# Graph attention and a ternary FFN on one core: key blocks of nine chunks, normalisation with an accumulator, earlier thresholds and output slabs

## The edit

- Key blocks hold nine chunks of 128 keys in place of eight: 11 blocks in place of 13.
- The load of b1 signals a semaphore of its own; ScalarE no longer waits for it before stage 1.
- VectorE's normalisation has an accumulator output, `unit`, that nothing reads.
- The matmul that sums |W| over partitions moves into turn 8, ahead of the second value product, with its result in other columns; thresholds, signs and the first ternary slabs move into turn 9.
- ScalarE splits output slabs 6 and 7 in turn 8 in place of turn 9, and TensorE's output parts of slab 6 follow those of bank 2.
- The merge of mask tile 0 moves into turn 0, ahead of the second half of `project_out`.

```diff
-CPI = 8
+CPI = 9
-COMPARED = (range(0, 3), range(3, 6), range(6, 8))
+COMPARED = (range(0, 3), range(3, 6), range(6, 9))
...
-                        sp.dma_start(b1c[:], b1).then_inc(const_in, 16)
+                        sp.dma_start(b1c[:], b1).then_inc(b1_in, 16)
...
-            eng.wait_ge(const_in, 32)
+            eng.wait_ge(const_in, 16)
...
                 if i == TURNS - 1:
-                    split_out(6)
+                    eng.wait_ge(gsum_all, 2)
+                    signs(0, 0, 0)
                 exp(p, 0)
                 exp(p, 1)
                 turn(f, 4)
...
                 if i == TURNS - 1:
-                    split_out(7)
-                    eng.wait_ge(gsum_all, 2)
-                    signs(0, 0, 0)
+                    signs(0, 0, 1)
...
                 if i == PAIRS:
                     split_out(5)
+                    split_out(6)
...
+                if i == PAIRS:
+                    split_out(7)
                 project_out(i, 1)
...
-            signs(0, 0, 1)
             signs(1, 1, 0)
...
-                    dve.wait_ge(const_in, 32)
+                    dve.wait_ge(b1_in, 16)
...
-                        if k % 2 == 0:
+                        if k in (2, 4):
                             make_mask(k // 2)
...
-                    v.tensor_scalar(probs[:, k], probs[:, k], sm[:, 1, k:k + 1], None, ALU.mult).then_inc(normed, 1)
+                    v.tensor_scalar(probs[:, k], probs[:, k], sm[:, 1, k:k + 1], None, ALU.mult, ALU.add,
+                                    accum_out=unit[:, k:k + 1]).then_inc(normed, 1)
...
                 if i == TURNS - 1:
                     thresholds()
+                    ternary(0, 0, 0)
...
+                if i == TURNS - 1:
+                    ternary(0, 0, 1)
...
                 if i == 0:
                     split_pair(0)
+                    make_mask(0)
...
-            ternary(0, 0, 0)
-            ternary(0, 0, 1)
...
                 wait(pe, pv_summed, p * 2 - 1 + h)
+                if p == PAIRS - 2 and h == 1:
+                    pe.wait_ge(gsum_made, 1)
+                    t_.matmul(bank[BANK_GSUM][:, N:N + 2], ones[:], gsum[:], start=True, stop=True).then_inc(gsum_all, 1)
...
             last = PAIRS - 1
-            for y in range(2):
-                out_part(y, (6,))
-            pe.wait_ge(gsum_made, 1)
-            pe.wait_ge(pv_summed, 2 * PAIRS - 2)
-            t_.matmul(bank[BANK_GSUM][:, 0:2], ones[:], gsum[:], start=True, stop=True).then_inc(gsum_all, 1)
             out_part(2, range(4))
             turn(last, 4)
             turn(last, 5)
             out_part(2, range(4, 7))
-            out_part(3, range(3))
+            for y in range(2):
+                out_part(y, (6,))
             pv(last, 0)
             pv(last, 1)
-            out_part(3, range(3, 7))
-            out_part(4, range(2))
+            out_part(3, range(7))
...
-            out_part(4, range(2, KO))
+            out_part(4, range(KO))
```

More of the change, by code:

```diff
@@ L129, in gnn_ffn_kernel @@
         sm = sb("sm", [P, 3, 6], F32, early)
+        unit = sb("unit", [P, 6], F32, early)
         ew = sb("ew", [P, ETYPES], F32, early)
@@ L215, in gnn_ffn_kernel @@
         h2_made = [sem(f"h2_made{n}") for n in range(NT)]
-        b1_max, b1_all = sem("b1_max"), sem("b1_all")
+        b1_in, b1_max, b1_all = sem("b1_in"), sem("b1_max"), sem("b1_all")
         ffn_in = [[sem(f"ffn_in{m}{u}") for u in range(2)] for m in range(2)]
@@ L919, in thresholds, with ternary @@
                 dve.wait_ge(gsum_all, 1)
-                step(v.tensor_scalar(gsum[:], bank[BANK_GSUM][:, 0:2], 1.0 / (F * D), None, ALU.mult))
+                step(v.tensor_scalar(gsum[:], bank[BANK_GSUM][:, N:N + 2], 1.0 / (F * D), None, ALU.mult))
                 v.tensor_scalar(thr[:], gsum[:], EPS, 0.5, ALU.add, ALU.mult).then_inc(gsum_all, 1)
+            def ternary(t, u, m):
+                dve.wait_ge(sgn_made, t * 2 + m + 1)
+                if m == 0:
+                    wait(dve, hid_done, t - 1)
+                else:
+                    wait(dve, y_step, t - 1)
+                v.scalar_tensor_tensor(out=tern[:, m, u], in0=stream[:, 2 * m + u], scalar=thr[:, m:m + 1],
+                                       in1=sgn[:, m, u], op0=ALU.is_gt, op1=ALU.min).then_inc(tern_made, 1)
             def stage2(i):
@@ L964, in _ @@
                 stage2(i)
[L966 to L975, removed]
             def residual(k):
```

## The computation

```python
def layer(x, src, dst, etype, ...):            # x: 384 x 1024, 12672 edges, 16 heads of 64
    h = layernorm(x)
    q, k, v = (h @ w.T + b for w, b in ((wq, bq), (wk, bk), (wv, bv)))
    q2, k2, v2 = (a @ w.T + b for ...)         # a second projection of each, wiq, wik, wiv
    mask = full((384, 384), -inf); mask[src, dst] = softplus(ew)[etype - 1]   # last edge wins
    # diagonal: w[3] where unset
    attn = softmax(q2 @ k2.T / 8 + mask)
    x = x + (attn @ v2) @ wo.T + bo
    h = layernorm(x)
    t1, t2 = ternary(W1), ternary(W2)          # clip(round(W / (mean|W| + 1e-5)), -1, 1)
    return x + relu(h @ t1.T + b1) @ t2.T + b2 # W1: 4096 x 1024, W2: 1024 x 4096
```

## The kernel as it stood

| | |
|---|---|
| span of the profiled execution | 545.1 us |
| its own time | 547.18 us |
| median of 3 timed runs | 550.35 us |
| TensorE busy | 479.0 us (88%) |
| VectorE busy | 355.5 us (65%) |
| ScalarE busy | 318.3 us (58%) |
| GpSimd busy | 197.6 us (36%) |
| mean granted clock of TensorE | 0.964 |

### One profiled run, no edit

One profiled execution on the slowest core, in us unless ns is written; L12 is line 12 of the kernel. 1 busy time (PEld: TensorE's weight loads), 2 busy tenths in 40 slices (PEclk: granted clock), 3 DMA queues, 4 the chain that ended last, 5 costly groups with the idle time before them and its releaser, 6 DMA issues.

```text
span 545.1 us, 8109 instructions
## 1 busy us (share of the span) xinstructions
PE 479.0 (88%) x2611; PEld 367.7 (67%) x2611; DVE 355.5 (65%) x746; ACT 318.3 (58%) x547; POOL 197.6 (36%) x171
## 2 busy tenths in 40 slices
PE   0989799999996288898889887988999999999992
PEld 0989799998885186787778665875555555555551
DVE  4586656566653587778777884686756756556552
ACT  7354687667764156666776662417575665665741
POOL 4778577666677245535354521100110100000001
PEclk9999899999999588999899998999999999999998
DMA  8984999989892835253535152203566565665613
GB/s 280 369 281 161 395 390 351 327 308 356 330 362 98 325 119 192 84 188 117 192 126 204 60 190 117 87 29 122 191 225 194 192 219 191 206 206 184 222 42 115
DMA packets 38020, 113.76 MB, mean 209 GB/s; under 512 B 7206, under 2 KB 11500, under 8 KB 37996
## 3 DMA queue, kind: packets, MB, share of 16 engines
q1 hardware_dynamic: 34828, 113.41, 58.6%
q0 software_dynamic: 3168, 0.06, 0.4%
HBM read 108.82 MB, written 4.62 MB: 208 GB/s over the span
## 4 chain that ended last, share of the span: by engine, by line
PE 48%; DVE 17%; DMA 14%; ACT 8%; issue 5%; POOL 5%; SPq 2%; POOLq 0%; ACTq 0%
PE bank L1258 15%; PE bank L1291 15%; DMA mask_table<-value,cell 7%; DVE probs L869 6%; PE bank L1062 5%; PE bank L1063 5%; PE bank L1064 5%; DMA stream<-in_ffn_slabs 4%; POOL mask_table L422 4%; ACT probs L573 3%; DVE pT_lo L877 3%; DVE probs L860 2%; PE bank L1182 2%; ACT stream L526 1%; DMA hT_lo<-mask_table 1%
## 5 line engine op out<-in xcount | busy, mean ns | idle before, releaser
L422 POOL DMA_INDIRECT mask_table<-value,cell x99 | 106.1, 1071 | 46.2 <-issue 23.0
L974 DVE SCALAR_TENSOR_TENSOR tern<-stream,thr,sgn 128x1024 f16<-128x1024 f32 x64 | 79.3, 1280 | 18.6 <-PE bank L1291 18.5
L1258 PE MATMUL bank<-h_hi,tern 128*128 128x384 f16 (+2 forms) x272 | 83.6, 317 | 2.6 <-DVE h_lo L994 2.6
L1258 PE MATMUL bank<-h_lo,tern 128*128 128x384 f16 (+2 forms) x272 | 83.6, 317 | 0.0
L526 ACT ACTIVATE stream<-stream 128x1024 f32<-128x1024 f32 x64 | 67.6, 1058 | 24.9 <-DMA stream<-in_ffn_slabs 24.5
L553 ACT ACTIVATE sgn<-stream,thr 128x1024 f16<-128x1024 f32 x64 | 69.7, 1133 | 0.0
L1062 PE MATMUL bank<-hT_hi,w_hi 128*128 128x384 f32 x184 | 62.5, 339 | 6.2 <-DVE w_lo L753 6.2
L573 ACT ACTIVATE probs<-probs,sm 128x384 f32<-128x384 f32 x48 | 29.2, 610 | 58.7 <-DVE sm L860 57.9
L1063 PE MATMUL bank<-hT_lo,w_hi 128*128 128x384 f32 x184 | 62.2, 338 | 0.0
L1064 PE MATMUL bank<-hT_hi,w_lo 128*128 128x384 f32 x184 | 62.1, 337 | 0.0
L1291 PE MATMUL bank<-tern,act_hi 128*128 128x512 f16 x192 | 57.3, 379 | 1.1 <-DVE act_lo L1027 1.1
(11 more groups left out here) (160 smaller groups left out, 981.2 us busy)
## 6 DMA issues: line engine op xcount, KB each, us to landing
stream<-in_ffn_slabs SPq DMA_DIRECT2D x128, 512.0 KB, 4.4
raw<-in_w_slabs SPq DMA_DIRECT2D x56, 512.0 KB, 5.6
probs<-key_scratch SPq DMA_DIRECT2D x12, 512.0 KB, 6.9
mask_table<-zeros SPq DMA_DIRECT2D x4, 576.0 KB, 7.9
mask_table<-value,cell POOLq DMA_INDIRECT x99, 5.5
xs<-in_x SPq DMA_DIRECT2D x3, 512.0 KB, 4.8
out<-xs SPq DMA_DIRECT2D x6, 256.0 KB, 2.2
hT_lo<-mask_table SPq DMA_DIRECT2D x2, 384.0 KB, 5.2
```

The source lines that it names most:

```text
L422: g.indirect_dma_start(out=tables[t], out_offset=bass.IndirectOffsetOnAxis(ap=cell[:, c:c + 1], axis=0), in_=value[:, c:c + 1], in_offset= ...
L974: v.scalar_tensor_tensor(out=tern[:, m, u], in0=stream[:, 2 * m + u], scalar=thr[:, m:m + 1], in1=sgn[:, m, u], op0=ALU.is_gt, op1=ALU.min ...
L1258: ins = t_.matmul(bank[BANK_HID + u][:, at], tern[:, 0, u, ko * P:(ko + 1) * P], h[:, ko, at], start=(ko == 0 and part == 0), stop=(ko == ...
```

## Expected

TensorE, gapless in the second half's loop, was taken as immovable there and as setting the turns afterwards. Turns 12, mask 6 and output slab 4 us sum to 22 us off 550.35: about 529 us, between 522 and 540.

## Measured

Run time went down by 5.3%.

The changed kernel takes 519.41 us (median of 4 runs, 518.37 to 523.1) beside 549.04 us before (4 runs): ratio 0.9473, 95% interval 0.9413 to 0.9533, 28.9 us less. The forecast was 529, between 522 and 540: the direction held, the size was too small.

A forecast was written before the change was run, and what follows sets the result against it.

The forecast's parts named there:

- The cause, and what sets a turn afterwards: Head-pair turns: the accumulating normalisation takes about 0.55 us whatever GpSimd does, and TensorE then sets the turn.
- The argument for it: Normalisation: the key compares, which have accumulators and take 0.35 us, don't stretch beside GpSimd, so the new form shouldn't.
- The size of that term: Head-pair turns: 12 us gained, from TensorE's 16.8 us of standing before the transposes, 4.8 us of it the first mask's.
- The mask: Before the first scores: blocks of nine ready tables some 7 us earlier, less about 1 us for merging: 6 us gained.
- Output slab 6: End of the turns: split a turn earlier, matmuls later, so the 4.0 us wait for its low half goes: 4 us.
- The load of b1: ScalarE's start: uncoupling this load gives nearly nothing, since ScalarE waits next for the first streamed slab.
- The first term: Head-pair turns: 12 us gained because TensorE no longer waits for the stretched normalisation before the transposes.

## Afterwards

### Why the prediction was right in direction and too small

The main cause of the outcome is the normalisation. Written as a `tensor_scalar` without accumulator, it took 0.42 us alone and up to 2.58 us while GpSimd split a weight slab; with an accumulator it takes 0.61 us (0.611 to 0.616 over all 48), beside GpSimd's splits too. The accumulator alone, in the kernel before, took 548.81 to 528.61 us, two thirds of the whole gain of 28.9 us; taken out of the changed kernel, it left 537.65 us. Cutting GpSimd's splits to 8 of 1024 columns, with the old normalisation, gave 529.63 us in one run. So what was taken away is the wait of VectorE for GpSimd.

- **The cause, and what sets a turn afterwards: right.** The prediction held that the new form would take 0.55 us and not stretch, and that TensorE would set the turn. Measured are 0.61 us and, between the first and the last turn, turns of 15.07 to 15.24 us in which TensorE is busy from end to end. The Trainium skill, SBUF — State Buffer, section "Who interferes with whom", says that `tensor_scalar` can take the port pair that VectorE shares with GpSimd, "not the form that also writes out its accumulator", and that an instruction with two SBUF inputs contends with a GpSimd instruction that reads SBUF. The traces agree with both: 2.57 us without accumulator, 0.61 with it, and 2.76 us for a `scalar_tensor_tensor` of two SBUF operands that takes 0.62 alone.
- **The argument for it: wrong, so that the new form didn't stretch was in part luck.** It was inferred from the key compares, which have accumulators and take 0.35 us beside GpSimd. But beside nearly all of them GpSimd only issued scatters. One of the few that met a tensor operation of GpSimd stretched: 0.57 us at 24.05 us in the changed kernel; in the kernel before the longest, 0.49 us at 20.80 us, also stood beside an addition of GpSimd's. The compares have two operands from SBUF. The normalisation written with two such operands and no accumulator stretched to 2.76 us beside a slab split, and the kernel took 561.33 us.
- **The size of that term: wrong, and this is the step that failed.** The prediction took 12 us, TensorE's idle time before the transposes (16.8 us less 4.8 for the first mask). With the accumulator alone the seven turns took 108.4 us in place of 128.4, 20.0 us less: 12.7 us of idle time, much as forecast, and 7.4 us of TensorE's busy time, which the forecast left out of its sum (it said only that the clock might return a little more). Most of that part came from two things that the trace before already showed. First, the six transposes took 1.07 us at each such wait, because the second three waited for the second normalisation; after, they take 0.66 (the last row below). That is 0.4 us a turn, and it stood in the trace as busy time, so the prediction took 15.7 us of TensorE work for a turn that holds 15.24. A turn of 17.54 us lost 1.76 + 0.41 = 2.2 of the 2.3 us so. Second, in two turns of seven the clock fell after the wait: those turns took 19.05 us at a granted clock of 0.91, and the nine matmuls after the transposes stood 0.32 us apart in place of 0.18, at a granted clock of 0.50 (1.2 in place of 2.4 GHz), 2.88 us in place of 1.58. With no wait in the turns the clock stays at 1.00. So six turns gave 2.3 us each, 13.8 us, and two of them 3.2 us more with the clock. The last of the seven gave 1.6 us more than 2.3 (19.65 us before, 15.72 after): there GpSimd also subtracts output slabs beside the normalisations (2.35 us at 312.51). The first, with normalisations of 1.22, 1.20 and 1.00 us, gave 1.5 (18.08 to 16.62). The chain of waits of the kernel before, in a turn in which the clock fell (start, length):

```profile
209.01 2.58 DVE probs L869
211.59 0.04 issue
211.64 1.11 PE bank L1182 x6
212.75 0.32 PE bank L1062
213.07 0.32 PE bank L1063
```

  in a turn in which it didn't:

```profile
228.06 2.58 DVE probs L869
230.65 0.04 issue
230.69 1.07 PE bank L1182 x6
231.77 0.18 PE bank L1062
231.95 0.18 PE bank L1063
```

  and, of the transposes, in the changed kernel:

```profile
219.83 0.66 PE bank L1187 x6
```

  The Trainium skill, TensorE: Matmul & The Clock Gate, section "What's actually happening", tells of a gate with a half rate and a full rate that follows how busy the array has been. The trace agrees on the two rates: 0.32 against 0.18 us between the same matmuls, at a granted clock of 0.50 and of 1.00. TensorE had stood 1.75 and 1.76 us before the two falls, but 1.71 to 1.76 us in the four turns without one as well, so the stand by itself doesn't tell which turn is hit.
- **The mask: 6 us forecast, 5.0 measured; the size held within the noise, the way to it did not.** With eight chunks a block and the merge back in its old place, the changed kernel took 524.66 us in place of 519.41. The means of the first normalisation's start, over the traces with eight and with nine chunks, differ by 5.7 us. The prediction took GpSimd's wait for cells at 101.64 us as its last. The trace before has two more behind it, 2.36 us at 114.12 and 2.28 us at 126.60. In all those waits fell from 12.7 to 3.5 us, and the last is now at 68.97 us, for chunk 27; yet the last scatter starts only 3.8 us earlier in that pair of traces, as the scatters go on at about 1.5 us each (99 from 25.38 to 171.20 us). That 6 us came near is in part luck. The merge placed ahead of the key tile cost nothing that shows: VectorE stands 1.59 us before mask 1 all the same. No run moved the merge alone.
- **Output slab 6: 4 us forecast, 5.3 measured by times and 4.6 by the traces.** With the end of the turns put back as it was, the changed kernel took 524.62 us. The wait of 4.0 us before the matmuls of slab 6 was right, and again the matmuls behind it ran slower, 0.43 us apart in place of 0.23, until the clock was back. The earlier thresholds and ternary slabs were put back in the same run, so their share isn't shown.
- **The load of b1, freed from ScalarE's first wait, gives nearly nothing: it looks right, but no run undid it alone.** ScalarE's wait of 7.8 us for b1 is gone, and it waits 11.3 us in place of 1.4 for the first streamed slab, on which it starts even later, at 31.0 us against 29.1.

The sum was 12 + 6 + 4 = 22 us. Measured are 19.7 (accumulator alone) + 5.0 (mask) + 5.3 (end of the turns) = 30.0, beside 28.9 for all together, within the intervals. The first term alone was 7.7 us too small, more than the 6.9 us by which the sum fell short.

### What to carry to other kernels

An operation of VectorE whose longest time is a multiple of its shortest (0.42 and 2.58 us), and long only while GpSimd runs a tensor operation, may be waiting for GpSimd; making GpSimd's operation tiny in one run shows whether it is. Then try a form that doesn't wait, even if it is slower alone (0.61 us), and time it beside the very operation of GpSimd that it will meet: two forms of nearly the same speed alone, 0.61 and 0.62 us, ended 33 us apart. A wait costs TensorE more than the idle time in front of one group: add the stretch inside the group that is counted as busy, and the matmuls behind it that run at a lower clock. Here 12 us of idle time before the transposes stood for 20 us.

### What was not expected of the hardware

- An accumulator alone doesn't keep VectorE from waiting: a key compare with an accumulator and two operands from SBUF took 0.57 us in place of 0.35 beside GpSimd's addition. The normalisation as `scalar_tensor_tensor` of probs with itself, without accumulator, took 0.62 us alone and 2.76 beside GpSimd's subtraction, and the kernel 561.33 us; a `scalar_tensor_tensor` with one of its tensors in PSUM and no accumulator took 0.61 us beside such a subtraction, as it does elsewhere.
- The start times don't tell who waits: in a turn before the change VectorE's record starts at 228.06 us and GpSimd's at 228.07, yet GpSimd's subtraction took its usual 2.35 us and VectorE's took all of the delay.
- A stand of 1.75 or 1.76 us was followed by half clock in two of the turns (19.05 us), and one of 1.71 to 1.76 us wasn't in four others (17.54 us where nothing else waited).
